# Selective-scan stage: B and C rows broadcast by DMA from a DRAM scratch tensor, and the gate multiply one scan later

## The chip, the cores and the metric

The kernel runs on one core of one Trainium2 chip. The metric is the device time of one execution in microseconds (us); the kernel before takes 1395.0 us (median of three runs, 1393.72 to 1395.22). The engines named below are PE (TensorE, matrix products), DVE (VectorE), ACT (ScalarE), POOL (GpSimd) and SP, which only starts transfers. Each works through its own program in order, and they wait for each other on semaphores.

## The reference

Two sequences of 512 tokens with 512 features pass through two layers: attention and a quantised feed-forward, then a selective state-space block ("scan") and a feed-forward with low-rank experts. The change is in the scan block, whose core is (x is the normalised input, u the convolved half of its projection, Bm and Cm have 16 columns):

```python
u = silu(conv(x @ W_in_u.T) + conv_b)                      # 1024 channels
dt, Bm, Cm = split(u @ Wx.T, [32, 48])                     # 32, 16 and 16 columns
dt, Bm, Cm = rmsnorm(dt), rmsnorm(Bm), rmsnorm(Cm)         # each with its weights
delta = softplus(dt @ Wdt.T + dt_bias)
state = exp(delta_t * A) * state + (delta_t * u_t) * B_t   # per channel, 16 states
y_t = sum over the 16 states of state * C_t
out = ((y + u * D) * silu(gate)) @ W_out.T
```

## The kernel before

Time runs along the free axis of a tile, channels lie on the 128 partitions. The scan stage has 16 blocks, k = 0 to 15: batch k // 8, channel group k % 8 of 128 channels. Each block has 8 steps p of two states each, so that 128 steps q = 8 k + p make the stage. For one step, on tiles of 128 x 1024:

- ACT writes the decays exp(delta * A) into PSUM (`decay`, L1354, twice).
- DVE multiplies delta * u by the two B rows (`times_b`, L855); for p = 3 and 7 POOL does this (`pool_times_b`, L1087).
- DVE runs the recurrence (`scan`, L869), POOL multiplies the states by the two C rows (`times_c`, L1098), and PE adds the result into one PSUM bank through an identity (`sum_states`, L1700), two steps behind.

After a block's eighth sum DVE multiplies the bank by silu(gate) (`gate`, L877); only then may PE begin the next block's sum in that bank, which it does with the product by D (L1699). PE also makes, once a block, delta's projection (`delta_in`, L1660), the gate's projection (`to_gate`, L1713) and a copy of delta * u into bank 0, from which `times_b` of the next block reads (`copy_du`, L1667). The output projection of the finished groups of channels (`out_group`, L1719) is spread over blocks 4 to 6 and 9 to 15 by a table of half steps; DVE adds its result in L884.

A multiplication by B_t or C_t needs each of 16 rows of 512 values on all 128 partitions (tiles BR and CR, one set at a time for a batch). Before, each row is made so: the normalised rows PN (`scaled_rows`, L820) are split by ACT and DVE into three bf16 parts (`split`, L1288 to L1297 and L829, L832), PE multiplies a one-hot matrix with them (`row`, L1649), and ACT copies the PSUM bank to BR or CR (`row`, L1310). There are 64 rows. 18 of batch 0 are made ahead of the scan, in the front stage; the other 14 in block 0; the 32 of batch 1 in blocks 7 to 9, where a row of BR or CR may be overwritten only after its last use in block 7. All rows after the 18th pass through one bank (MISC), one after another.

The front stage projects the input (L1615), convolves on DVE (`convolve`, L806 and L809) and applies silu on ACT (L1262), 16 times, j = 0 to 15. With j = 13 ACT also does the first softplus and the first decays.

The order on every engine is that of the program text; there is no scheduler.

## Time and profile before

| what | us |
|---|---|
| median of the runs | 1395.0 |
| profiled execution, its own time | 1396.57 |
| its span, first to last instruction | 1394.7 |
| front stage of the scan block, to the first scan | 701.5 to 789.9 |
| scan stage, 16 blocks, first scan to last scan's end | 789.9 to 1257.6 |

The profile is of one execution. A row of the timeline gives the start, the duration and the engine; the bracket at its end is the time in which the engine stood idle before it, and what ended it. Block boundaries below are the starts of the first scan of each block. A TensorE clock of 1.00 is the full 2.4 GHz, 0.50 is 1.2 GHz.

### The profile page before, as it was taken

How to read it: one execution, taken by the hardware profiler on the slowest of the kernel's cores; microseconds unless marked ns; L12 is line 12 of the kernel's file. 1: busy time of each engine (PE TensorE's matmuls, PEld its weight loads, DVE VectorE, ACT ScalarE, POOL GpSimd, SP SyncE). 2: the span in 40 equal slices, each digit the busy share in tenths (PEclk: the TensorE clock that was granted, in tenths of full speed). 3: DMA queues.
4: the chain of work that ended last, by engine and by line, in shares of the span. 5: the costliest groups of instructions: out<-in, count | busy, mean ns of one | idle time of the engine just before them, and what ended most of it. 6: DMA issues, size and time to landing. Idle time of an engine off the chain costs nothing. (4 is left out here: it accounts for less than half of the span.)

```text
span 1394.7 us, 12398 instructions
## 1 busy us (share of the span) xinstructions
PE 1186.6 (85%) x3800; PEld 510.2 (37%) x3800; DVE 1127.3 (81%) x1295; ACT 839.8 (60%) x1071; POOL 583.9 (42%) x454
## 2 busy tenths in 40 slices
PE   6768888888677899988799687799888999998998
PEld 3423333332333344433343232233323333345543
DVE  7877888885999999999566679999956999995311
ACT  1148888888798888986025786566665566642100
POOL 0266666654000000000000287998856899892000
PEclk9959999999888999999799898999978999998899
DMA  6000000000000000020000000100001002010000
GB/s 263 1 1 1 2 1 2 2 2 1 16 16 30 16 27 0 0 75 1 17 0 1 0 8 8 38 16 8 8 8 38 8 14 99 8 54 19 8 23 30
DMA packets 26256, 30.35 MB, mean 22 GB/s; under 512 B 7792, under 2 KB 16240, under 8 KB 25936
## 3 DMA queue, kind: packets, MB, share of 16 engines
q1 hardware_dynamic: 26192, 29.57, 6.4%
q8 instruction: 32, 0.52, 0.2%
q14 instruction: 32, 0.26, 0.1%
HBM read 27.33 MB, written 2.10 MB: 21 GB/s over the span
## 5 line engine op out<-in xcount | busy, mean ns | idle before, releaser
L1098 POOL TENSOR_TENSOR arena<-arena 128x1024 f32<-128x1024 f32 x128 | 301.3, 2365 | 82.3 <-DVE arena L869 64.0
L869 DVE TENSOR_TENSOR_SCAN arena<-psum,arena 128x1024 f32<-128x1024 f32 x128 | 290.6, 2279 | 5.8 <-issue 3.5
L1700 PE MATMUL psum<-arena 128*128 128x512 f32 x512 | 264.6, 630 | 14.4 <-POOL arena L1098 14.0
L1186 ACT ACTIVATE arena<-arena 128x1024 f32<-128x1024 f32 (+2 forms) x210 | 223.9, 1106 | 50.1 <-DVE arena L702 37.3
L1354 ACT ACTIVATE psum<-arena 128x512 f32<-128x512 f32 (+1 forms) x256 | 166.1, 682 | 119.3 <-DVE arena L869 118.1
L702 DVE SCALAR_TENSOR_TENSOR arena<-arena 128x1024 f32<-128x1024 f32 (+2 forms) x182 | 207.1, 1189 | 0.0
L633 DVE TENSOR_REDUCE arena<-psum 128x1 f32<-128x512 f32 x256 | 169.8, 685 | 41.5 <-PE psum L1472 39.1
L1586 PE MATMUL psum<-arena 128*128 128x512 f32 (+1 forms) x352 | 166.2, 634 | 15.9 <-ACT arena L1221 15.9
L993 POOL TENSOR_TENSOR arena<-arena 128x4 f32<-128x4 f32 x8 | 8.9, 1114 | 376.5 <-DVE arena L526 376.5
L1700 PEld LDWEIGHTS psum<-arena 128*128 128x128 f32 x512 | 99.8, 201 | 147.1 <-issue 103.5
L1137 ACT ACTIVATE arena<-psum 128x1024 f32<-128x1024 f32 x128 | 126.1, 1021 | 39.1 <-PE psum L1490 39.0
L1010 POOL TENSOR_TENSOR arena<-arena 128x1024 f32<-128x1024 f32 x42 | 98.7, 2351 | 107.1 <-ACT arena L1174 107.1
L855 DVE TENSOR_TENSOR arena<-psum,arena 128x1024 f32<-128x1024 f32 x96 | 116.4, 1213 | 16.3 <-PE psum L1667 13.8
L1472 PE MATMUL psum<-arena 96*128 96x512 bf16 x256 | 104.3, 415 | 14.1 <-DVE arena L633 13.5
L1586 PEld LDWEIGHTS psum<-arena 128*128 128x128 f32 (+1 forms) x352 | 70.3, 202 | 108.6 <-issue 88.2
L1571 PE MATMUL psum<-arena 128*128 128x512 f32 (+1 forms) x176 | 85.4, 639 | 11.7 <-issue 8.9
L1490 PE MATMUL psum<-arena 98*128 98x512 bf16 x256 | 77.9, 388 | 15.9 <-ACT arena L1137 13.8
L1087 POOL TENSOR_TENSOR arena<-arena 128x1024 f32<-128x1024 f32 x32 | 75.3, 2354 | 7.1 <-PE psum L1615 7.1
L1501 PE MATMUL psum<-arena 128*32 128x512 f32 x512 | 69.0, 610 | 0.1
L1719 PE MATMUL psum<-arena 128*128 128x512 f32 x128 | 65.3, 601 | 2.8 <-DMA arena<-w_out 2.8
L1713 PE MATMUL psum<-arena 128*128 128x512 f32 x128 | 65.6, 594 | 2.0 <-DVE arena L838 1.9
L983 DVE TENSOR_TENSOR arena<-arena,psum 128x512 f32<-128x512 f32 x8 | 5.5, 689 | 74.0 <-PE psum L1803 74.0
(163 smaller groups left out, 1601.0 us busy)
## 6 DMA issues: line engine op xcount, KB each, us to landing
arena<-w SPq DMA_DIRECT2D x20, 256.0 KB, 3.0
arena<-w_in SPq DMA_DIRECT2D x16, 256.0 KB, 2.8
arena<-w_out SPq DMA_DIRECT2D x4, 1024.0 KB, 5.7
arena<-w SPq DMA_DIRECT2D x1, 2752.0 KB, 18.2
arena<-x SPq DMA_DIRECT2D x2, 1024.0 KB, 8.9
arena<-arena SPq DMA_DIRECT2D x128, 1.0 KB, 1.7
arena<-w_in SPq DMA_DIRECT2D x1, 2048.0 KB, 8.2
arena<-lora_b SPq DMA_DIRECT2D x1, 2048.0 KB, 10.9
```

The costliest lines, as they stand in the source:

```text
L633: V.tensor_reduce(MX[:, g % 2, t, j:j + 1], bank(n % 2), AXX, ALU.max, negate=True).then_inc(max_read, 1)
L702: V.scalar_tensor_tensor(acc, mark, step, acc, ALU.mult, ALU.add).then_inc(done, 2)
L855: V.tensor_tensor(DB[:, r % 2], bank(0).unsqueeze(1).broadcast_to([P, 2, S]), BR[:, 2 * p:2 * p + 2, :], ALU.mult)\
L869: V.tensor_tensor_scan(HF_[:, q % HN, :], bank(2 + 2 * (q % 2), 2), db.rearrange("p n t -> p (n t)"), 0.0, ALU.mult, ALU.add).then_inc(sca ...
L1010: G_.tensor_tensor(dst, acc, like(ETERM[:, s % 2], EARLY[u]), ALU.add).then_inc(e_add, 1)
L1098: G_.tensor_tensor(G[q % GN], HF_[:, q % HN, :], CR[:, 2 * p:2 * p + 2, :].rearrange("p n t -> p (n t)"), ALU.mult)\
L1137: A.activation(PR[:, step % 3, 2 * q:2 * q + 2, :], bank(2 + 2 * q, 2).rearrange("p (j t) -> p j t", j=2), ACT.Exp, scale=HD ** -0.5)\
L1186: A.activation(like(MARK[:, t % NMARK], unit), src, ACT.Sign, scale=float(SIGNS[i][0]), bias=const("edge_bias", src.shape[0])[:, i:i + 1]) ...
L1354: A.activation(psum[:, at_ + h:at_ + S], D[k % 2][:, h:S], ACT.Exp, scale=AC[:, NS * (k % DC) + n:NS * (k % DC) + n + 1]).then_inc(da_done, 1)
L1472: T.matmul(bank(n % 2), QT[0:KROWS, g % 4, j, t * P:t * P + P], QT[0:KROWS, g % 4, REP, :], start=True, stop=True).then_inc(max_ps, 1)
L1586: mm = T.matmul(bank(2 + 2 * w + b)[0:n], DQT[:, h % 2, w, c, 0:n], XNT[:, c, b * S:b * S + S], start=(c == 0), stop=(c == EC - 1))
L1700: mm = T.matmul(bank(YS), ident, G[q % GN][:, h * S:h * S + S], start=False, stop=(p == PER - 1 and h == 1))
```

## The change

The rows are no longer made by PE and ACT. SP stores the normalised B and C rows of a batch in a DRAM tensor (`put_rows`, two stores of 16 x 512), waits for them, and reads each pair of rows back with a source that is the same for all 128 partitions (`spread`, 16 transfers of 128 x 1024, 512 KB each, per batch). `times_b`, `pool_times_b` and `times_c` now wait for the transfer of their pair. For batch 1 each transfer waits for the last use of the pair that it overwrites (`next_rows`). Splitting, one-hot products and copies go, on all engines. Besides, `gate` stands after the scan of p = 2 instead of p = 1.

```diff
+            def spread(buf, p, b, x, done):
+                rows = ROWS[b, x, 2 * p:2 * p + 2, :].rearrange("n t -> (n t)").unsqueeze(0)
+                sp.dma_start(buf[:, 2 * p:2 * p + 2, :].rearrange("p n t -> p (n t)"), rows.broadcast_to([P, 2 * S])).then_inc(done[p], 16)
+            def put_rows(b):
+                sp.wait_ge(pn_done, b + 1)
+                for x, a in enumerate((RK, 64)):
+                    sp.dma_start(ROWS[b, x], PN[b][a:a + NS]).then_inc(st_rows, 16)
+                sp.wait_ge(st_rows, 32 * (b + 1))
+            def next_rows(p):
+                q = BQ_ - PER + p
+                if q in BY_POOL:
+                    sp.wait_ge(dbp_done, BY_POOL.index(q) + 1)
+                else:
+                    sp.wait_ge(dbu_done, RANK[q] + 1)
+                spread(BR, p, 1, 0, ld_b)
+                sp.wait_ge(g_done, q + 1)
+                spread(CR, p, 1, 1, ld_c)
             for k in range(NK):
+                if k == 2:
+                    put_rows(0)
+                    for p in range(PER):
+                        spread(BR, p, 0, 0, ld_b)
+                        if p:
+                            spread(CR, p - 1, 0, 1, ld_c)
+                    spread(CR, PER - 1, 0, 1, ld_c)
+                if k == DC + 1:
+                    for p in range(PER - 2):
+                        next_rows(p)
                 if k >= 2:
                     sp.wait_ge(g_ps, k - 1)
                 c = k % DC
                 sp.dma_start(WG[:, k % 2], wi[:, :, DI + c * P:DI + c * P + P]).then_inc(ld_wg[k % 2], 16)
+                if k == DC + 1:
+                    for p in range(PER - 2, PER):
+                        next_rows(p)
                 if k == 4:
-                    sp.wait_ge(cs_done, NB)
+                    put_rows(1)
...
                 if k % DC == 0:
-                    dve.wait_ge(row_ev, ROW["B", k // DC, 2 * p + 1] + 1)
+                    dve.wait_ge(ld_b[p], 16 * (k // DC + 1))
...
             times_b(0)
-            dve.wait_ge(row_ev, FRONT)
-            clear(5)
...
-                if k >= 1 and p == 1:
+                if k >= 1 and p == 2:
                     gate(k - 1)
...
                     if u == 20:
-                        pe.wait_ge(row_ev, 2 * NS)
+                        pe.wait_ge(conv_done, NK)
                         mean_square(1)
-                    for i in ROW_AT.get(u, ()):
-                        row(i)
```

On VectorE, at the turn from block 2 to block 3 in the kernel before; L855 is `times_b`, L869 `scan`, L877 `gate`, L838 `delta`:

```order
L855 TENSOR_TENSOR arena<-psum,arena 128x1024
L869 SCALAR_TENSOR_TENSOR arena<-psum,arena 128x1024
L877 TENSOR_TENSOR arena<-psum,arena 128x512
L869 SCALAR_TENSOR_TENSOR arena<-psum,arena 128x1024
L855 TENSOR_TENSOR arena<-psum,arena 128x1024
L869 SCALAR_TENSOR_TENSOR arena<-psum,arena 128x1024
L838 TENSOR_TENSOR arena<-arena,psum 128x512
```

The same place in the changed kernel; L849 is `times_b`, L863 `scan`, L871 `gate`, L832 `delta`:

```order
L849 TENSOR_TENSOR arena<-psum,arena 128x1024
L863 SCALAR_TENSOR_TENSOR arena<-psum,arena 128x1024 x2
L871 TENSOR_TENSOR arena<-psum,arena 128x512
L849 TENSOR_TENSOR arena<-psum,arena 128x1024
L863 SCALAR_TENSOR_TENSOR arena<-psum,arena 128x1024
L832 TENSOR_TENSOR arena<-arena,psum 128x512
```

One scan (that of p = 2, for which POOL multiplies the next step's B rows) has moved ahead of the gate.

On TensorE, in block 8 of the kernel before; L1649 is a one-hot product for a row, L1700 a sum of states, L1660 delta's projection, L1699 the product by D that waits for the gate:

```order
L1700 MATMUL psum<-arena 128x512
L1649 MATMUL psum<-arena 128x512 x2
L1700 MATMUL psum<-arena 128x512
L1660 MATMUL psum<-arena 128x512
L1649 MATMUL psum<-arena 128x512
L1700 MATMUL psum<-arena 128x512
L1649 MATMUL psum<-arena 128x512
L1699 MATMUL psum<-arena 128x512
L1700 MATMUL psum<-arena 128x512
L1649 MATMUL psum<-arena 128x512 x2
```

The same place in the changed kernel; L1616 is a sum of states, L1582 delta's projection, L1615 the product by D, L1629 a gate product:

```order
L1616 MATMUL psum<-arena 128x512 x5
L1582 MATMUL psum<-arena 128x512
L1616 MATMUL psum<-arena 128x512
L1615 MATMUL psum<-arena 128x512
L1616 MATMUL psum<-arena 128x512 x6
L1629 MATMUL psum<-arena 128x512
```

The row products between the sums are gone; the order of the rest is as it was.

SP in the kernel before, from the first two gate weights (L482) on; L485, L488 and L491 load the output weights, L492 the experts':

```order
L482 DMA arena<-w_in 128x4x128 x5
L485 DMA arena<-w_out 128x4x512
L482 DMA arena<-w_in 128x4x128 x6
L488 DMA arena<-w_out 128x4x512
L482 DMA arena<-w_in 128x4x128 x3
L491 DMA arena<-w_out 128x4x512
L492 DMA arena<-lora_b 128x8x512
```

SP in the changed kernel; L457 stores rows, L451 broadcasts them, L485 loads gate weights, L491 and L494 output weights:

```order
L485 DMA arena<-w_in 128x4x128 x2
L457 DMA rows<-arena 16x512 x2
L451 DMA arena<-rows 128x1024 x16
L485 DMA arena<-w_in 128x4x128 x3
L457 DMA rows<-arena 16x512 x2
L491 DMA arena<-w_out 128x4x512
L485 DMA arena<-w_in 128x4x128 x4
L451 DMA arena<-rows 128x1024 x12
L485 DMA arena<-w_in 128x4x128
L451 DMA arena<-rows 128x1024 x4
L485 DMA arena<-w_in 128x4x128
L494 DMA arena<-w_out 128x4x512
```

The gate weights of blocks 2 and later, and each load of output weights, now stand behind row transfers that wait for other engines.

## Rows read from the trace of the kernel before

**Rows 1.** The page: the span of the profiled execution and its instructions.

```profile
span 1394.7 us, 12398 instructions
```

**Rows 2.** Stretches (start:end length, busy us of each engine, clock, DMA share, GB/s).

```profile
789.90:821.00 31.10, 23.75 (x51) 9.36 (x52) 25.60 (x16) 22.48 (x39) 20.62 (x10) 0.78 0.02 5
821.00:854.10 33.10, 25.70 (x53) 9.55 (x51) 28.37 (x21) 26.54 (x38) 26.62 (x12) 0.95 0.04 12
854.10:885.50 31.40, 25.09 (x47) 9.04 (x46) 30.63 (x20) 17.92 (x27) 24.64 (x12) 0.89 0.11 36
885.50:911.20 25.70, 20.90 (x45) 7.89 (x45) 25.63 (x18) 16.37 (x25) 24.44 (x12) 1.00 0.06 18
...
992.80:1024.20 31.40, 25.46 (x58) 9.42 (x56) 25.91 (x18) 20.91 (x36) 24.54 (x12) 0.89 0.02 6
1024.20:1066.60 42.40, 34.68 (x67) 12.64 (x67) 25.90 (x17) 28.71 (x45) 24.41 (x12) 0.76 0.02 7
1066.60:1098.30 31.70, 27.60 (x59) 10.88 (x58) 26.41 (x19) 16.11 (x25) 24.57 (x12) 0.95 0.14 45
```

**Rows 3.** The same view: blocks 4 to 6, then blocks 10 to 15.

```profile
911.20:992.80 81.60, 77.35 (x172) 31.99 (x171) 79.55 (x53) 49.66 (x74) 73.47 (x34) 0.98 0.03 10
1098.30:1257.60 159.30, 150.40 (x340) 62.17 (x339) 156.96 (x105) 93.03 (x138) 144.45 (x65) 1.00 0.13 43
```

**Rows 4.** Groups by line (count, busy us, mean ns, idle before and releasers).

```profile
L1098 POOL TENSOR_TENSOR arena<-arena 128x1024 f32<-128x1024 f32 x128 | 301.3, 2365 | 82.3 <-DVE arena L869 64.0 <-PE psum L1700 11.1 <-ACT arena L1310 6.8
L869 DVE TENSOR_TENSOR_SCAN arena<-psum,arena 128x1024 f32<-128x1024 f32 x128 | 290.6, 2279 | 5.8 <-issue 3.5 <-ACT psum L1354 2.2
L855 DVE TENSOR_TENSOR arena<-psum,arena 128x1024 f32<-128x1024 f32 x96 | 116.4, 1213 | 16.3 <-PE psum L1667 13.8 <-ACT arena L1310 1.3
L1310 ACT ACTIVATE arena<-psum 128x512 f32<-128x512 f32 x64 | 37.1, 593 | 30.2 <-PE psum L1649 29.2
L1649 PE MATMUL psum<-arena 80*128 80x512 bf16 x64 | 27.0, 440 | 27.1 <-ACT arena L1310 26.7 <-DVE arena L829 0.2
```

**Rows 5.** Timeline of block 8: DVE at the gate.

```profile
1040.59 0.69 DVE L877 TENSOR_TENSOR arena<-psum,arena 128x512 f32<-128x512 f32 x1 [9.36 <-PE psum L1700]
```

**Rows 6.** Timeline of the front stage, DVE and PE, and the first scan.

```profile
731.40 0.81 DVE L806 TENSOR_SCALAR arena<-psum,arena 128x512 f32<-128x512 f32 x1 [1.13 <-PE psum L1615]
735.70 0.81 DVE L806 TENSOR_SCALAR arena<-psum,arena 128x512 f32<-128x512 f32 x1 [1.13 <-PE psum L1615]
755.18 0.81 DVE L806 TENSOR_SCALAR arena<-psum,arena 128x512 f32<-128x512 f32 x1 [0.41 <-PE psum L1615]
783.97 0.81 DVE L806 TENSOR_SCALAR arena<-psum,arena 128x512 f32<-128x512 f32 x1 [8.34 <-PE psum L1615]
789.94 2.28 DVE L869 TENSOR_TENSOR_SCAN arena<-psum,arena 128x1024 f32<-128x1024 f32 x1
...
777.62 1.09 PE L1649 MATMUL psum<-arena 80*128 80x512 bf16 x2 [4.92 <-ACT arena L1310]
```

**Rows 7.** Timeline of block 1: DVE at delta.

```profile
835.92 0.69 DVE L838 TENSOR_TENSOR arena<-arena,psum 128x512 f32<-128x512 f32 x1 [2.76 <-ACT psum L1344]
```

**Rows 8.** Timeline of blocks 3 and 4: gate, product by D, copy of delta * u.

```profile
891.88 1.10 PE L1699 MATMUL psum<-arena 128*128 128x512 f32 x2 [1.73 <-POOL arena L1098]
...
916.84 0.67 DVE L877 TENSOR_TENSOR arena<-psum,arena 128x512 f32<-128x512 f32 x1
917.60 1.83 PE L1699 MATMUL psum<-arena 128*128 128x512 f32 x2 [1.72 <-POOL arena L1098]
933.11 1.02 PE L1667 MATMUL psum<-arena 128*128 128x512 f32 x2
934.17 1.22 DVE L855 TENSOR_TENSOR arena<-psum,arena 128x1024 f32<-128x1024 f32 x1 [1.01 <-PE psum L1667]
```

**Rows 9.** Issue of the last broadcast load, and a stretch while it lands.

```profile
arena<-base_b SPq DMA_DIRECT2D x1, 256.0 KB, 6.0
...
1254.00:1256.00 2.00, 2.00 (x6) 0.94 (x5) 2.00 (x2) 1.86 (x2) 2.00 (x2) 1.00 1.06 390
```

More of the change, by code:

```diff
@@ L111 @@
 GATE_U = (9, 10, 11, 13)
-FRONT = NS + 2
-ROW_J = {j: range(4 * (j - DC - 4), 4 * (j - DC - 4) + 4) for j in range(DC + 4, NK)}
-ROWS = []
-def rows():
-    r = [[("B", b, n) for n in range(NS)] for b in range(NB)]
-    c = [[("C", b, n) for n in range(NS)] for b in range(NB)]
-    ROWS.extend(r[0] + c[0])
-    for n in range(0, NS, 2):
-        ROWS.extend(r[1][n:n + 2] + c[1][n:n + 2])
-rows()
-ROW = {row: i for i, row in enumerate(ROWS)}
-ROW_AT = {}
-for i, row in enumerate(ROWS):
-    if row[1] == 0 and i >= FRONT:
-        ROW_AT.setdefault(i - FRONT, []).append(i)
-    elif row[1] == 1:
-        j, f = divmod(i - 2 * NS, 4)
-        ROW_AT.setdefault(2 * (BQ_ - PER) + 3 + int(3.1 * j + 0.8 * f), []).append(i)
 WO_GROUPS = [(0, (0, 1, 2, 3)), (0, (4, 5, 6, 7)), (1, (0, 1, 2, 3)), (1, (4, 5))]
@@ L201, in constants @@
     put("mean", mean)
-    pick = np.zeros((SP_, NS), np.float32)
-    for part in range(3):
-        pick[32 * part:32 * part + NS] = np.eye(NS)
-    put("pick", pick)
     freq = (1.0 / 10000.0 ** (np.arange(0, HD, 2, dtype=np.float32) / np.float32(HD))).astype(np.float32)
@@ L315, in build @@
         WO = at(42024, 4 * E).rearrange("p (c n) -> p c n", c=4)
[L316 to L317 removed]
+        SS, SQ, RMS = (at(42024 + S * k, S, SP_) for k in range(3))
+        ROWS = nc.dram_tensor("rows", (NB, 2, NS, S), F32, kind="Internal").ap()
         DU = at(44072, 2 * S).rearrange("p (k t) -> p k t", k=2)
         PN = [at(45096, S, SP_), at(45096 + S, S, SP_)]
[L320 removed]
         AC = at(46376, P)
@@ L820, in scaled_rows @@
                 V.scalar_tensor_tensor(PN[b], SS, LW[:, 0:1], RMS, ALU.mult, ALU.mult).then_inc(pn_done, 1)
-            def split(b, part):
-                x, last = divmod(part, 2)
-                dst, a = ((BS, RK), (CS, 64))[x]
-                src, hi, mid, res = (t[a:a + NS] for t in (PN[b], WB[:, 0], WB[:, 1], RES2))
-                if last:
-                    dve.wait_ge(mid_done, NB * b + x + 1)
-                    V.tensor_tensor(dst[64:64 + NS], res, mid, ALU.subtract).then_inc((bs_done, cs_done)[x], 1)
-                else:
-                    dve.wait_ge(hi_done, NB * b + x + 1)
-                    V.tensor_tensor(res, src, hi, ALU.subtract).then_inc(res_done, 1)
             def delta(k):
@@ L884, in add_scan @@
                 V.tensor_tensor(X[:, i, :], X[:, i, :], ps, ALU.add).then_inc(x_scan, 1)
-            dve.wait_ge(ln_tr, 3 * NT)
-            own.step(V.memset(CS, 0.0))
-            own.step(V.memset(BS, 0.0))
-            own.wait()
-            V.tensor_copy(PICK, const("pick", SP_).unsqueeze(2).broadcast_to([SP_, NS, P])).then_inc(pick_done, 1)
             clear(3)
@@ L895, in _ @@
                     scaled_rows(0)
-                for part in {DC + 2: (0,), DC + 3: (1, 2), DC + 4: (3,)}.get(j, ()):
-                    split(0, part)
+                    clear(5)
                 if j == NK - 2:
@@ L916, in _ @@
                     scaled_rows(1)
-                if 13 <= q < 21 and q % 2:
-                    split(1, (q - 13) // 2)
             statistics(3, 0)
@@ L1361, in _ @@
                     root(0)
-                for i in ROW_J.get(j, ()):
-                    row(i)
                 silu_u(j)
-                for part in {DC + 1: (0,), DC + 2: (1, 2), DC + 3: (3,)}.get(j, ()):
-                    split(0, part)
                 if j == NK - 3:
@@ L1375, in _ @@
                         decay(0, h)
-            for i in range(ROW_J[NK - 1][-1] + 1, FRONT):
-                row(i)
             A.preload_act_table_set("natural_log_exp_and_others")
-            act.wait_ge(row_ev, FRONT)
             act.wait_ge(zero_done, 2)
@@ L1384, in _ @@
                     decay(q, h)
-                for u in (2 * q - 4, 2 * q - 3):
-                    for i in ROW_AT.get(u, ()):
-                        row(i)
                 if q == 1:
                     squares(1)
-                if 12 <= q < 20 and q % 2 == 0:
-                    split(1, (q - 12) // 2)
                 if q == 11:
@@ L1670, in _ @@
                 to_u(j, 0)
-                for i in ROW_J.get(j, ())[0:2]:
-                    row(i)
                 to_u(j, 1)
@@ L1677, in _ @@
                     mean_square(0)
-                for i in ROW_J.get(j, ())[2:]:
-                    row(i)
                 if j == DC + 3:
                     delta_in(0)
-            for i in range(ROW_J[NK - 1][-1] + 1, FRONT):
-                row(i)
             pe.wait_ge(conv_done, NK - 1)
```

66 lines of the change are left out of this document (6 added, 60 removed).

## The prediction

> **What bounds the kernel now.** I read the page first for the frame (the span of 1394.7 us, [rows 1]), then the stage table by stretches, then the groups by line, and last the timeline at the places where the table shows a loss. Of the stage table the reader should take one comparison: the length of a block against VectorE's busy time in it. In block 3 the two are 25.70 and 25.63 us [rows 2]: VectorE is never idle, and its eight scans of 2.279 us and six multiplications of 1.213 us [rows 4] come to 25.5 us. That is the floor of the stage. POOL, with 24.44 us, stands close behind it, and PE has 20.90. Blocks 4 to 6 and 10 to 15 are also near the floor: 81.6 against 79.55, and 159.3 against 156.96 us [rows 3], 4.4 us idle in nine blocks.
>
> The other blocks are not. Blocks 0, 1 and 2 take 31.10, 33.10 and 31.40, and blocks 7, 8 and 9 take 31.40, 42.40 and 31.70 us [rows 2]. These are the blocks in which rows are made or split. The groups by line say how the loss arises: ACT's copies of rows are 64 of 593 ns and waited 29.2 us for PE, and PE's row products waited 26.7 us for those copies [rows 4]. The two engines hand one bank back and forth, each behind its other work, and everything that follows in PE's program is late: in block 8 the gate on VectorE stands 9.36 us waiting for the last sum [rows 5]. PE's clock there is 0.76 instead of 1.00 [rows 2], so that the sums themselves also take longer.
>
> **The change, part by part: rows out of the scan stage.** Where the row work goes I set a block to what block 3 shows plus half a microsecond for small waits, 26.2 us, and to 26.8 where one addition of the output projection is in it.
> - Block 0: 31.10 to 26.2, a gain of 4.9. Fourteen products and copies go; VectorE was busy 25.60 of the 31.10.
> - Block 2: 31.40 to 26.2, a gain of 5.2. Its VectorE time of 30.63 contains the split instructions, which go too.
> - Blocks 7 and 8: 31.40 and 42.40 to 26.2 each, gains of 5.2 and 16.2. Block 9: 31.70 to 26.8, a gain of 4.9.
> - Block 1: no gain taken. What holds it is the second batch's root and the softplus behind it, for which VectorE waits 2.76 us at delta [rows 7]. The mean square that root needs stands on PE behind the product by D, and so behind the gate, which now comes a scan (2.3 us) later. I set that against the split instructions that leave this block.
>
> Bounds of this part: below, no block under 25.7; above, a startup of block 0 and a block 9 that keep a third of their loss, 3 us more.
>
> **Rows out of the front stage.** Convolutions start every 4.29 us while nothing else is on PE (731.40, 735.70). The one for j = 11 starts at 755.18 and there are four more; with one projection of delta between them (about 0.9 us, as for any product of 512 columns) the last would start at 755.18 + 0.9 + 4 x 4.29 = 773.2 instead of 783.97, 10.8 us earlier. Most of the lateness is at one place: PE stands 4.92 us before a row product because ACT has the copy of an earlier row behind the first softplus, the first decays and a table load [rows 6]. That is the upper end, 10.8. It isn't all gained: what is late next is ACT's silu for j = 14, still behind the softplus, the decays and the table load, and the copy of delta * u that PE makes after it. The lower end is 4.9, PE's wait alone. I take 8, since the products of rows before 777.62 go as well.
>
> **The new transfers.** Each batch is 16 transfers of 512 KB, 8.4 MB. The trace has no read of one DRAM row for 128 partitions on its own, but it has one of half the size, the bias, as the last of three loads: landed 6.0 us after its issue, and while it was under way the 16 queues moved 390 GB/s [rows 9]. At that rate a batch takes 21.5 us; if each transfer stood alone and took the bias load's whole 6.0 us, 96 us. I take 21.5, as the 390 was reached with the broadcast among the loads. Batch 0: the normalised rows stand in VectorE's program ahead of the convolution for j = 10, so they are there before 755.18 [rows 6]; with 2 us for the stores (my estimate, a third of the bias load's time) the last pair lands by about 779, before the first scan at 782. Batch 1: a pair may be overwritten after its last use in block 7 and is needed one block, 26 us, later; at 1.3 us a transfer there is room for two transfers a step. So the cost is taken as nothing, covered by the six convolutions in the first case and by a whole block in the second. SP itself is not late: the gate weights and output weights behind the row transfers are needed some steps after the waits are met. An issue on SP costs no compute engine anything.
>
> **The gate one scan later.** This one I cost against the change. PE may start a block's sums only after the gate. In block 3 it stood idle 1.73 us before the product by D [rows 8]; with one more scan ahead of the gate that becomes about 3.9. What is behind it on PE is the whole next block, and the one with a date is the copy of delta * u for the following block. In block 4 the gate ends at 917.51 and this copy at 934.13, 16.6 us later; VectorE arrived 15.65 us after its gate and waited 1.01 [rows 8]. One scan of 2.3 us has now moved ahead of the gate, so VectorE arrives 13.4 us after it. The copy needs 16.6 if PE is slowed as in block 4 (its first product took 1.83 instead of 1.10 us, half clock), and about 15.0 if not: a clock of 0.98 over 81.6 us is 3.3 us at half clock, 1.6 us of lost work [rows 3, 8]. The wait is then 3.2 or 1.6 us. This holds for the blocks in which four output products lie between gate and copy, which by the table are 4, 6, 10 and 12; blocks 13 and 14 have three, the rest two or fewer, where the copy comes about 0.9 us earlier for each product that is missing and VectorE's 13.4 us nearly suffice. Four blocks make 6.4 to 12.8, with blocks 13 and 14 up to 17. On the other side, at most the 4.4 us of idle time in these blocks can be won, because the sum is always ready at a later gate. I take a loss of 8 in all, near the four blocks at 2 us.
>
> **Sum.** 8 + 4.9 + 0 + 5.2 + 5.2 + 16.2 + 4.9 = 44.4 gained, 8 lost: 36.4 us. The profiled execution would go from 1396.57 to 1360.2; it was 1.6 us above the median of the runs, so the median goes from 1395.0 to 1358.6.
>
> **Rivals.**
> 1. The gate's move costs nothing or helps. For it: a gate that comes later finds its sum ready, and PE is not the fuller engine in a clean block (20.90 of 25.70 us) [rows 2]. Against it: the date of the copy above. Then 44.4 to 48.8 us, about 1348.
> 2. PE falls to half clock at nearly every gate. For it: gaps of 1.72 and 1.73 us stood before the product by D in blocks 4 and 3, and after the one PE ran at 1.2 GHz, after the other not [rows 8]; a gap of 3.9 is longer than both. Then some 1.6 us more in ten of the blocks, a loss of 20 to 24 instead of 8: about 1372. Against it: blocks with output products fill the gap. The Trainium skill, "TensorE: Matmul & The Clock Gate", Part 1, has the throttled state as the default, released by activity; by that rule the longer gap makes this case likelier, and block 4's row agrees with it, block 3's does not yet.
> 3. The row work hides another limit, such as ACT's own chain in blocks 0 to 2 and the front, and half of those gains (9 us) and a third of those in blocks 7 to 9 don't come: about 1376. Against it: ACT is busy only 16.37 of 25.70 us in block 3 [rows 2].
> 4. On the other side: 128 reads of the same few DRAM rows don't run at 390 GB/s. The place is VectorE and POOL at the first use of each pair, in blocks 0 and 8. At 6.0 us a transfer a batch takes 96 us against some 50 us of cover (for batch 0 from 757 to the first scan and one block beyond, for batch 1 two blocks from the first release to the last need), so 46 us are lost twice, and the change is slower by 92 - 36 = 56 us, about 1451. It decides from about 4.2 us a transfer, 125 GB/s: 2 x (67 - 50) is about 36. Against it: the broadcast load above.
>
> **How the numbers follow.** Chances: the forecast 0.50 (its own range 1352 to 1365), rival 1 0.22, rival 2 0.14, rival 3 0.09, rival 4 0.05. The range of 1346 to 1374 holds the forecast, rivals 1 and 2 and leaves out most of 3 and all of 4. Within 0.2% (2.8 us), which is about what a measurement of this kernel can tell from no change, only a half-way case of rival 4 falls: 0.01. Slower 0.04, faster 0.95.
>
> **What would show it.** Block lengths by the starts of the scans: 7, 8 and 9 at 26 to 27 us, with PE's clock in block 8 near 1.00; block 2 at 26, block 1 still at 32 to 33 with VectorE waiting about 5 us at delta. The first scan at about 782 instead of 789.94. Waits of VectorE for the copy of delta * u in blocks 4, 6, 10 and 12, of 1.5 to 3 us, and no wait at the gate. The last broadcast of batch 0 landed before the first scan. The forecast is wrong if VectorE or POOL wait for transfers in blocks 0 or 8, if blocks 4 to 6 and 10 to 15 together change by less than 2 or more than 17 us, or if the first scan starts after 785.

## The result, and the profile after

The changed kernel takes 1376.8 us (median of four runs, 1376.3 to 1379.2) against 1394.4 us for the kernel before (four runs, 1393.7 to 1395.2): a ratio of 0.9877 with a 95% interval of 0.986 to 0.989. It is 17.6 us faster where 36.4 us were forecast, and its time lies above the range. The profiled execution took 1379.2 us.

First the page of the changed kernel: its span, four groups by line (count, busy us, mean ns, idle before and its releaser), and the issue row of the new transfers (count, KB each, median us to landing).

```profile
span 1377.4 us, 12174 instructions
...
L1084 POOL TENSOR_TENSOR arena<-arena 128x1024 f32<-128x1024 f32 x128 | 299.2, 2354 | 76.4 <-PE psum L1616 44.3
L863 DVE TENSOR_TENSOR_SCAN arena<-psum,arena 128x1024 f32<-128x1024 f32 x128 | 288.8, 2276 | 2.4 <-POOL arena L1071 2.4
L1616 PE MATMUL psum<-arena 128*128 128x512 f32 x512 | 270.0, 648 | 6.9 <-POOL arena L1084 6.7
...
L849 DVE TENSOR_TENSOR arena<-psum,arena 128x1024 f32<-128x1024 f32 x96 | 116.6, 1216 | 21.0 <-PE psum L1589 19.7
...
arena<-rows SPq DMA_DIRECT2D x32, 512.0 KB, 7.5
```

The instructions of the row work are gone (12,398 to 12,174). The multiplications by B (L849, before L855) now wait 19.7 us for PE's copy of delta * u, where they waited 13.8 us [rows 4]. PE's sums over the states (L1616) have a mean of 648 ns; with the gate at its old place it is 613 (the run of the rows alone, below). No group of VectorE or POOL names a transfer as its releaser, so the broadcasts stayed under cover. All 16 of the first batch had landed at 780.3 us, 5.3 us ahead of the first scan.

Then the stretches, cut at the first scan of each block (start:end length, busy us of PE, PE's weight loads, VectorE, ACT and POOL, clock, DMA share, GB/s): blocks 0 to 3, then 7 to 9, then blocks 4 to 6 and 10 to 15 as one row each.

```profile
785.50:812.40 26.90, 20.09 (x41) 8.13 (x40) 25.16 (x16) 16.37 (x25) 20.79 (x10) 0.87 0.03 10
812.40:846.60 34.20, 28.89 (x51) 10.34 (x49) 26.60 (x19) 20.20 (x28) 25.06 (x12) 0.80 0.03 8
846.60:873.70 27.10, 22.83 (x44) 8.79 (x43) 25.75 (x18) 16.54 (x25) 23.55 (x12) 0.81 0.03 7
873.70:900.90 27.20, 23.69 (x47) 9.36 (x48) 25.75 (x18) 16.35 (x25) 24.42 (x12) 0.87 0.16 52
...
989.40:1017.20 27.80, 23.90 (x48) 9.57 (x47) 25.78 (x18) 16.81 (x26) 24.23 (x12) 0.88 0.64 225
1017.20:1045.30 28.10, 23.78 (x48) 9.30 (x48) 25.83 (x17) 16.90 (x26) 24.48 (x12) 0.88 0.34 104
1045.30:1072.10 26.80, 24.49 (x56) 10.01 (x55) 26.36 (x18) 15.03 (x23) 24.52 (x12) 1.00 0.12 42
...
900.90:989.40 88.50, 81.20 (x171) 33.66 (x172) 79.71 (x53) 48.94 (x72) 73.97 (x34) 0.92 0.03 9
1072.10:1244.80 172.70, 155.85 (x335) 64.66 (x334) 157.98 (x104) 92.21 (x136) 144.30 (x65) 0.94 0.12 40
```

Against [rows 2] and [rows 3] the reader should see two opposite movements. Where row work stood, blocks are shorter: block 0 by 4.2 us, 2 by 4.3, 7 by 3.6, 8 by 14.3 and 9 by 4.9. Where none stood, blocks are longer: 4 to 6 by 6.9 us and 10 to 15 by 13.4, and block 3, which had been at the floor, by 1.5. Block 1 is longer by 1.1, although its split instructions are gone. In all these longer stretches the clock is lower than before (0.92 for 0.98 in blocks 4 to 6, 0.94 for 1.00 in 10 to 15, 0.87 for 1.00 in block 3, 0.80 for 0.95 in block 1). Together with the front (first scan 785.5 for 789.9, of which 3.6 us were lost in unchanged stages ahead of it, so that the front itself gained 8.0) and a tail behind the last scan that was 4.4 us shorter (last section), the blocks make up the 17.3 us by which the spans differ.

Two places show where the lengthening arises. The first is block 4; the rows are from the timelines of VectorE and PE (start, us, engine, line, [idle before <-releaser]).

```profile
908.70 0.67 DVE L871 TENSOR_TENSOR arena<-psum,arena 128x512 f32<-128x512 f32 x1
909.47 2.04 PE L1615 MATMUL psum<-arena 128*128 128x512 f32 x2 [3.19 <-issue]
922.81 0.69 DVE L878 TENSOR_TENSOR arena<-arena,psum 128x512 f32<-128x512 f32 x1 [2.75 <-PE psum L1635]
926.04 1.02 PE L1589 MATMUL psum<-arena 128*128 128x512 f32 x2
927.10 1.22 DVE L849 TENSOR_TENSOR arena<-psum,arena 128x1024 f32<-128x1024 f32 x1 [1.41 <-PE psum L1589]
```

The gate (L871) no longer waits, but PE stood idle 3.19 us ahead of the product by D (L1615), and the pair of products there took 2.04 us, half clock, where it took 1.10 in block 3 before [rows 8]. VectorE then waited twice: 2.75 us at an addition of the output projection (L878), 1.41 us for the copy of delta * u (L849). From the gate's end (909.28, at the start of the next instruction) to the copy's arrival are 17.8 us; VectorE without its waits would have been there after 17.8 - 2.75 - 1.41 = 13.6.

The second place is block 1: PE, ACT and VectorE.

```profile
821.01 2.05 PE L1615 MATMUL psum<-arena 128*128 128x512 f32 x2 [2.87 <-POOL arena L1084]
824.56 1.89 PE L1572 MATMUL psum<-arena 80*80 80x512 f32 x2
826.49 0.68 ACT L1261 ACTIVATE arena<-psum,arena 80x512 f32<-80x512 f32 x1 [5.46 <-PE psum L1572]
831.04 0.66 ACT L1296 ACTIVATE psum<-psum,arena 128x512 f32<-128x512 f32 x1
831.80 0.69 DVE L832 TENSOR_TENSOR arena<-arena,psum 128x512 f32<-128x512 f32 x1 [7.56 <-ACT psum L1296]
```

The product for the second batch's mean square (L1572) stands on PE behind the product by D and so behind the gate. ACT waits 5.46 us for it at the root (L1261), softplus (L1296) stands behind the root, and VectorE waits 7.56 us at the addition of delta (L832), where it was 2.76 us [rows 7].

### The profile page after: what moved, and what is told of

It reads as the page before. It is cut to its first block and busy times, and to the rows that moved or that the text cites. A ratio compares the mean times of both kernels' runs of the same rounds, so it can differ in the third digit from the quotient of the medians.

```text
span 1377.4 us, 12174 instructions
## 1 busy us (share of the span) xinstructions
PE 1170.4 (85%) x3736; PEld 503.2 (37%) x3736; DVE 1116.8 (81%) x1284; ACT 795.5 (58%) x991; POOL 581.4 (42%) x454
## 5 line engine op out<-in xcount | busy, mean ns | idle before, releaser
L863 DVE TENSOR_TENSOR_SCAN arena<-psum,arena 128x1024 f32<-128x1024 f32 x128 | 288.8, 2276 | 2.4 <-POOL arena L1071 2.4
L1616 PE MATMUL psum<-arena 128*128 128x512 f32 x512 | 270.0, 648 | 6.9 <-POOL arena L1084 6.7
L1526 PE MATMUL psum<-arena 128*128 128x512 f32 (+1 forms) x352 | 164.1, 627 | 17.4 <-ACT arena L1207 17.3
L1616 PEld LDWEIGHTS psum<-arena 128*128 128x128 f32 x512 | 103.8, 208 | 156.7 <-issue 130.7
L849 DVE TENSOR_TENSOR arena<-psum,arena 128x1024 f32<-128x1024 f32 x96 | 116.6, 1216 | 21.0 <-PE psum L1589 19.7
L1511 PE MATMUL psum<-arena 128*128 128x512 f32 (+1 forms) x176 | 86.9, 647 | 11.9 <-issue 8.9
L1629 PE MATMUL psum<-arena 128*128 128x512 f32 x128 | 66.3, 600 | 1.9 <-DVE arena L832 1.9
L1635 PE MATMUL psum<-arena 128*128 128x512 f32 x128 | 65.6, 603 | 2.3 <-DMA arena<-w_out 2.3
## 6 DMA issues: line engine op xcount, KB each, us to landing
arena<-w SPq DMA_DIRECT2D x1, 2752.0 KB, 17.8
```

What stands on the lines that cost most here:

```text
L849: V.tensor_tensor(DB[:, r % 2], bank(0).unsqueeze(1).broadcast_to([P, 2, S]), BR[:, 2 * p:2 * p + 2, :], ALU.mult)\
L863: V.tensor_tensor_scan(HF_[:, q % HN, :], bank(2 + 2 * (q % 2), 2), db.rearrange("p n t -> p (n t)"), 0.0, ALU.mult, ALU.add).then_inc(sca ...
L1526: mm = T.matmul(bank(2 + 2 * w + b)[0:n], DQT[:, h % 2, w, c, 0:n], XNT[:, c, b * S:b * S + S], start=(c == 0), stop=(c == EC - 1))
L1616: mm = T.matmul(bank(YS), ident, G[q % GN][:, h * S:h * S + S], start=False, stop=(p == PER - 1 and h == 1))
```

## The experiments

Theory A: the rows' removal came in full, and the gate's move cost far more than the 8 us taken for it. Rival B: the row work hid another limit, and its removal is worth only about 18 us. Once A held, the question was by which way the gate's move costs so much.

"Scan stage" below is the time from the start of the first to the start of the last of the 128 scans in the profiled execution: 465.4 us in the kernel before, 456.9 in the changed one. It leaves out what varies ahead of and behind the stage. Block lengths are worked out in the same way, from the starts of every eighth scan. Each run's ratio is to runs of the kernel before on the same chip.

### Rows alone

```diff
-                if k >= 1 and p == 2:
+                if k >= 1 and p == 1:
                     gate(k - 1)
```

> The changed kernel with the gate put back to one scan earlier (behind the second scan of the next block, as in the kernel before), so that only the rows come in the new way. Theory A, that the removal of the row work came as forecast and that the gate's move is what was given back: 1350 us, between 1345 and 1356, with blocks 4 to 6 back at about 81.6 us and blocks 10 to 15 at about 159.3 us. Rival B, that the row work was hidden by another limit and its removal is worth only what was measured: about 1376 us, with blocks 4 to 6 at 88 us whatever the gate's place.

Measured: 1349.8 us (1344.5 to 1352.7), a ratio of 0.9652 (0.9625 to 0.9679). Scan stage 426.1 us. Its stretches are block 2, blocks 4 to 6 and blocks 10 to 15:

```profile
840.10:865.80 25.70, 20.91 (x45) 7.88 (x45) 25.63 (x17) 16.37 (x25) 24.42 (x12) 1.00 0.04 13
...
891.60:971.50 79.90, 75.64 (x172) 31.32 (x171) 79.35 (x54) 49.66 (x74) 73.49 (x34) 1.00 0.04 13
1051.10:1212.10 161.00, 152.11 (x340) 62.63 (x339) 157.07 (x105) 93.03 (x138) 144.51 (x65) 0.99 0.13 42
```

Blocks 4 to 6 take 79.9 and 10 to 15 take 161.0 us, together 240.9, which is what [rows 3] add up to (81.6 + 159.3). Each of the two differs by 1.7 us, and most of that is the product by D: in block 4 it ran at full clock here (1.10 us) and at half clock before (1.83), in block 12 the other way round (2.00 and 1.10). Block 2 stands at the floor of 25.7 us, and the clock is back at 0.99 to 1.00. Theory A holds and B falls: without the gate's move the rows are worth 39.3 us in the scan stage alone.

### The gate's move alone

```diff
-                if k >= 1 and p == 1:
+                if k >= 1 and p == 2:
                     gate(k - 1)
```

(in the kernel before)

> The kernel before with its gate one scan later and nothing else changed. Theory A: slower by 18 to 28 us, so 1412 to 1422 us; blocks 4 to 6 go from 81.6 to about 88 us and blocks 10 to 15 from 159.3 to about 172 us. A milder form of A, if the blocks whose gate waited for TensorE anyway (7 to 9) take the move for nothing: about 1410 us. Rival B: no change, 1394 us, within 3 us.

Measured: 1418.6 us (1413.8 to 1422.6), a ratio of 1.0149 (1.012 to 1.0178), so about 21 us slower. Blocks 4 to 6 and 10 to 15:

```profile
915.90:1004.50 88.60, 81.33 (x171) 33.78 (x172) 79.82 (x54) 49.03 (x74) 74.13 (x34) 0.92 0.03 9
1108.60:1283.30 174.70, 156.72 (x335) 65.22 (x334) 157.99 (x104) 92.26 (x136) 144.28 (x65) 0.94 0.12 39
```

These stretches are 7.0 and 15.4 us longer than [rows 3], at the same lower clocks of 0.92 and 0.94 as in the changed kernel. Blocks 7 to 9 take 32.0, 42.5 and 29.7 us, 1.3 us less in sum than before: in blocks 8 and 9 the gate had waited for PE anyway (9.36 and 5.23 us), and a later place was free. Block 2 even falls by 3.5 us, from 31.4 to 27.9. There two of VectorE's split instructions (L832, L829) took 2.35 and 2.36 us in the kernel before, while POOL was at a multiplication, and 0.68 and 0.69 us here, where POOL stood idle as they started: 3.3 of the 3.5 us. So the move costs 23.8 us in the scan stage of the kernel before and 30.8 us (456.9 - 426.1) once the rows are gone. Of the 7 us between, blocks 7 to 9 make 4.4 and block 2 makes 4.9; the others go the other way by 2.2 in sum.

### The gate one scan earlier still

```diff
+                if k >= 1 and p == 1:
+                    gate(k - 1)
                 scan(q)
...
-                if k >= 1 and p == 2:
-                    gate(k - 1)
```

> The changed kernel with the gate ahead of the second scan of the next block, one scan earlier than in the kernel before and two earlier than in the changed one. Theory A says that each scan of delay costs TensorE's copy of delta*u its date; if that still binds at the old place, this gains once more, some 3 to 8 us below the run with the gate at the old place (about 1345 us). Its limit: the gate may not start ahead of the last output product of its block, so if VectorE then waits for TensorE at the gate for 0.5 to 1.5 us in each of 15 blocks, the run comes out 8 to 20 us above the one with the gate at the old place (about 1360 to 1370 us). Rival B: 1376 us, as the changed kernel.

Measured: 1373.4 us (1368.8 to 1375.8), a ratio of 0.9815 (0.9787 to 0.9842); scan stage 450.7 us. The group of the gate in the scan stage:

```profile
L871 DVE TENSOR_TENSOR arena<-psum,arena 128x512 f32<-128x512 f32 x15 | 10.4, 692 | 28.1 <-PE psum L1616 28.1
```

VectorE now stands 28.1 us in 15 gates for PE's last sum. The limit named in the expectation decided, and at 1.9 us a gate it was dearer than the 0.5 to 1.5 expected. The old place is between two losses: one scan earlier costs 24.6 us of scan stage, one later 30.8.

### The gate half a step later (a miss of design)

```diff
+                if k >= 1 and p == 2:
+                    gate(k - 1)
                 scan(q)
...
-                if k >= 1 and p == 2:
-                    gate(k - 1)
```

> The changed kernel with the gate half a step earlier: ahead of the third scan of the next block and not behind it, so one multiplication (1.2 us) behind the old place. If the loss grows with each us of delay, 1.2 of the 3.5 us of delay gives a third of the loss: about 1358 us. If there is slack at first and then a step (the copy's date against VectorE's need), about 1351 us. If VectorE only has to be past the second scan for TensorE to run dry, it is the whole loss: 1376 us.

Measured: 1350.3 us (1348.5 to 1353.2), a ratio of 0.9688 (0.9661 to 0.9715); scan stage 426.0 us. The run can't decide what it was meant to decide: the fourth pair of each block is multiplied on POOL, so no multiplication of VectorE stands between the two places and the order is that of the rows alone. It is a repetition of that run, and shows how well the times repeat: 1349.8 and 1350.3 us, and scan stages of 426.1 and 426.0 us.

### The gap ahead of the gate filled in four blocks

```diff
+                    if p == 0 and k in (2, 3, 7, 8):
+                        pe.wait_ge(rr_done, NB)
+                        if k > 6:
+                            pe.wait_ge(x_scan, TS_)
+                        for f in range(4):
+                            T.matmul(bank(MISC), ident, XNT[:, 0, 0:S], start=True, stop=True)
```

> The changed kernel with four added 512-column products, whose results are not used, on TensorE in the gap ahead of the product that waits for the gate, in blocks 2, 3, 7 and 8 alone. It tells apart two reasons for which the copy of delta*u is late behind a later gate. If it is the low clock after the gap (the product behind the gate takes 2.0 us at 1.2 GHz and 1.1 us at 2.4 GHz), those four blocks fall from 27.1, 27.2, 27.8 and 28.1 us to about 26 us and the product behind the gate takes 1.1 us there; the whole is about 1370 us. If it is the late start alone, the product still takes 1.1 us where the engine was kept busy but the blocks stay at 27 to 28 us, and the whole is 1376 us; if the added work itself delays the products behind it, the four blocks lengthen by up to 2 us each, 1380 to 1385 us.

Measured: 1369.6 us (1368.0 to 1372.0), a ratio of 0.9801 (0.9774 to 0.9828). The four blocks, and the product by D of block 3 from PE's timeline:

```profile
843.70:869.40 25.70, 24.41 (x52) 10.09 (x52) 25.63 (x17) 16.29 (x25) 23.81 (x12) 0.93 0.03 10
869.40:895.10 25.70, 25.14 (x56) 9.96 (x56) 25.63 (x17) 16.29 (x25) 24.99 (x12) 1.00 0.17 55
...
983.20:1009.00 25.80, 25.09 (x57) 9.96 (x56) 25.73 (x18) 16.15 (x25) 24.51 (x12) 1.00 0.73 243
1009.00:1036.40 27.40, 24.33 (x56) 9.83 (x55) 25.66 (x17) 17.48 (x27) 24.37 (x12) 1.00 0.37 134
```

```profile
878.00 1.10 PE L1621 MATMUL psum<-arena 128*128 128x512 f32 x2
```

With more work on PE, blocks 2, 3, 7 and 8 fall from 27.1, 27.2, 27.8 and 28.1 us to 25.7, 25.7, 25.7 and 27.5, which are the lengths of the run of the rows alone (25.7, 25.7, 25.7, 27.5). The gate is as late as in the changed kernel; what differs is the clock (0.93 to 1.00 for 0.81 to 0.88) and the product by D (1.10 for 2.05 us). In these four blocks, which have no output products between the gate and the copy, the low clock is therefore the whole of the loss. The other side of it stands in the run of the rows alone. In its blocks 3 and 7 the product by D also ran at half clock (2.04 and 1.95 us), and both stayed at 25.7 us: VectorE, a scan further from its need, found the copy ready. In block 12, which has four output products behind the gate, the half clock (2.00 us) had its price there too: VectorE waited 1.01 us for the copy, and the block took 27.4 us where the kernel before, at full clock, took 26.3. How long the low clock lasts counts as well: in those blocks 3 and 7 the copy started 12.0 and 12.1 us behind the product by D, at a block clock of 0.93, and in block 3 of the changed kernel 13.1 us, at 0.87. A half clock alone needn't cost; it does where it lasts and the late gate or the output products have used up the slack.

### The gap filled in eight blocks

```diff
-                    if p == 0 and k in (2, 3, 7, 8):
+                    if p == 0 and k in FILL:
                         pe.wait_ge(rr_done, NB)
-                        if k > 6:
-                            pe.wait_ge(x_scan, TS_)
+                        if FILL[k]:
+                            pe.wait_ge(x_scan, FILL[k])
...
+FILL = {2: 0, 3: 0, 4: 0, 6: 3, 7: 4, 8: 4, 10: 6, 12: 8}
```

> As the run with four added products (results not used) ahead of the gate's product in blocks 2, 3, 7 and 8, and the same in blocks 4, 6, 10 and 12, where in the changed kernel four output products stand on TensorE between the gate and the copy of delta*u; those four blocks took 30.7, 31.5, 30.3 and 30.4 us. If the low clock behind the gate is the greater part of their excess over 26 to 27 us, they fall by 2.5 to 4 us each and the whole is about 1357 us; if the queue of output products is, a warm clock takes 1.6 us off the copy's date and they fall by 1 to 2 us each, the whole about 1364 us; if the clock has no part in them, they stay and the whole is 1369 us.

Measured: 1368.9 us (1367.4 to 1371.3), a ratio of 0.9821 (0.9793 to 0.9848); scan stage 447.0 us, against 450.2 with four blocks filled. Blocks 4, 6, 10 and 12 take 27.9, 29.6, 29.6 and 28.9 us, 2.8, 2.0, 0.7 and 1.5 less than in the changed kernel; blocks 11 and 14, which were not filled, gave 3.1 of it back. Neither expectation was met as a whole: the blocks fell as with a queue behind the gate and a clock on top of it, but the time did not move: against the run with four blocks filled, 3.2 us less of scan stage meet a tail that is 4.6 us longer, as the router's products behind the scan took 6.6 us more in this profile than in that one (last section). Block 4 shows the queue at full clock (VectorE and PE):

```profile
900.43 0.67 DVE L872 TENSOR_TENSOR arena<-psum,arena 128x512 f32<-128x512 f32 x1
901.20 1.10 PE L1622 MATMUL psum<-arena 128*128 128x512 f32 x2 [0.49 <-POOL arena L1085]
911.78 0.69 DVE L879 TENSOR_TENSOR arena<-arena,psum 128x512 f32<-128x512 f32 x1
916.07 1.22 DVE L850 TENSOR_TENSOR arena<-psum,arena 128x1024 f32<-128x1024 f32 x1 [1.41 <-PE psum L1590]
```

The product by D takes 1.10 us, the wait at the addition (L879) of 2.75 us is gone, and the copy still comes 1.41 us late: 15.05 us behind the gate's end at 901.02, against 17.8 at half clock.

### Output products out of the way

```diff
+WO_U = {(g, t): WO_FROM[g] + WO_STEP[g] * t for g, t in WO_TILES}
+WO_U.update({(0, 0): 76, (0, 1): 92, (0, 2): 108, (0, 3): 124, (1, 2): 172})
...
-        WO_AT.setdefault(WO_FROM[g] + WO_STEP[g] * t + i, []).append((g, t, c))
+        WO_AT.setdefault(WO_U[g, t] + i, []).append((g, t, c))
```

(the additions on VectorE follow the same table; no added products in this run)

> The changed kernel, with five of the sixteen sets of four output products issued later, so that in blocks 4, 6 and 10 none stands between the gate and the copy of delta*u (they come behind that copy); blocks 11 to 15 keep theirs. If the queue on TensorE behind the gate is what lengthens those blocks, block 4, 6 and 10 fall from 30.7, 31.5 and 30.3 us to 27 to 28 us, as blocks 2 and 3 have without output products, while blocks 12 and 14 stay at 30 us: the whole about 1367 us. If it is the output products' mere presence in a block (their additions on VectorE, 0.66 us each, and waits at them), the time moves along with them and the whole is 1376 us.

Measured: 1371.8 us (1369.2 to 1374.1), a ratio of 0.9836 (0.9808 to 0.9863); scan stage 453.0 us. Blocks 4, 6, 10 and 12:

```profile
899.90:927.10 27.20, 23.70 (x47) 9.45 (x48) 25.72 (x17) 15.20 (x25) 24.07 (x11) 0.87 0.01 4
955.10:982.90 27.80, 25.56 (x55) 10.57 (x54) 26.41 (x19) 16.27 (x25) 24.46 (x12) 0.94 0.04 10
...
1068.90:1095.60 26.70, 24.46 (x53) 10.19 (x52) 26.32 (x19) 15.50 (x25) 23.58 (x12) 0.94 0.01 3
1125.00:1155.70 30.70, 25.59 (x52) 10.63 (x52) 26.40 (x18) 16.56 (x25) 24.36 (x12) 0.89 0.27 97
```

Block 4, 6 and 10 fall by 3.4, 3.8 and 3.6 us to 27.2, 27.8 and 26.7, and block 12, whose output products stayed, keeps 30.7. The queue behind the gate is real. But blocks 5, 8, 9 and 11 take 1.7, 1.6, 1.9 and 1.6 us more, and so most of it is given back. In blocks 5, 8 and 11 VectorE waits 1.0 to 1.3 us more at the additions of output products than in the changed kernel, and in block 9 it waits 2.28 us at the gate, where it was 0.37.

### The root out of block 1's chain

```diff
-                if q == 11:
+                if q == 13:
                     A.preload_act_table_set("natural_log")
                     root(1)
...
-                if q == 12:
+                if q == 14:
                     scaled_rows(1)
```

> The changed kernel with one more edit: ScalarE takes the root of the second batch's mean square two scans later, behind the two steps of softplus that it stood ahead of, and VectorE its scaled rows two scans later. Theory: in block 1 the later gate holds up TensorE's product for the mean square, which stands right behind the product that waits for the gate; the root waits for it on ScalarE, softplus behind the root, and VectorE's addition of delta for softplus, 7.56 us. With the root out of that chain the addition waits for about 0 to 1 us, block 1 falls from 34.1 us to about 27 us and the whole from 1377 to about 1370 us. Rival: the delay comes by another way (the low clock on the products for delta themselves), block 1 stays at 33 to 34 us and the whole at 1377 us.

Measured: 1369.7 us (1364.9 to 1372.1), a ratio of 0.9825 (0.98 to 0.985); scan stage 447.3 us. The addition of delta in block 1:

```profile
819.72 0.66 DVE L832 TENSOR_TENSOR arena<-arena,psum 128x512 f32<-128x512 f32 x1
```

The wait of 7.56 us is gone and block 1 falls from 34.1 to 28.5 us. Blocks 2, 3 and 4 fell by 1.4, 1.2 and 1.1 us besides; in blocks 2 and 4 the product by D now ran at full clock (1.10 and 1.14 us). In block 3 it ran at half (2.05 us), but the block's clock was 0.93 in place of 0.87, the copy started 11.9 us behind it in place of 13.1, and VectorE didn't wait. That the root brought these three gains isn't shown.

### Both remedies at the late gate

The edits of the last run and of the gap filled in eight blocks together.

> Both remedies on the changed kernel: the added products (results not used) in blocks 2, 3, 4, 6, 7, 8, 10 and 12 and the later root. If the low clock, the queue of output products and the root's chain are the whole of what the later gate costs, the blocks add up: block 1 at 27 to 28 us and the others as with the added products alone, together 1362 to 1364 us, and what is left against 1350 us is the output products' queue in blocks 4, 6, 10 to 12 and 14 (10 to 14 us). Rival: the waits shift from one block to the next and the sum stays at 1369 us.

Measured: 1355.5 us (1354.9 to 1364.8), a ratio of 0.9743 (0.9708 to 0.9777). Scan stage 437.3 us: of the 30.8 us that the gate's move costs, 19.6 are gone with the gate where it was. What is left against the run of the rows alone, 11.2 us, lies in blocks 4, 6, 10, 11, 12, 14 and 15 (1.6, 2.3, 2.3, 1.5, 0.5, 3.6 and 1.5 us more, less 1.9 in blocks 1 and 13), all of them blocks with output products. Block 1 keeps its whole gain of 5.6 us and seven of the eight filled blocks stay where they were (block 12 falls by 1.0 more), so the two remedies add up, and the rival, that the waits only shift, falls. That the sum comes so near the two single gains (9.9 and 9.6 us) is partly luck: without the filling the later root's other 4.0 us lay in blocks 2 to 4, and with it they lie in blocks 11, 12 and 14, where the clock was higher than in the run with eight blocks filled (1.00, 1.00 and 0.94 for 0.94, 0.94 and 0.89).

### A version for use

Two runs with the gate at its old place, on top of the rows. The first has the later root, and five sets of output products moved as above:

> The changed kernel with the gate back at the old place, the second batch's root of the mean square two scans later on ScalarE (behind the two steps of softplus that it stood ahead of) with its scaled rows two scans later, and five sets of output products behind the copy of delta*u as in the run that moves them. Theory: the wait of 2.76 us at the addition of delta in block 1 goes (block 1 from 29.5 to 26.7 us) and blocks 4, 6 and 10 lose up to 1 us each: 1345 us against 1350 us with the gate's place alone put back. Rival: three table loads of 1.28 us stand in ScalarE's way in block 1 wherever the root is, and the wait moves to the next scans: 1350 us.

Measured: 1353.6 us (1345.2 to 1355.2), a ratio of 0.969 (0.9657 to 0.9723); scan stage 429.4 us. Block 1 came down to 27.5 us as expected, but against the rows alone blocks 7, 8, 9 and 11 rose by 1.5, 1.5, 1.7 and 2.4 us: moving the output products costs here too. The second leaves them:

> The changed kernel with the gate at its old place and the later root, output products unmoved. Theory: block 1 falls from 29.5 to about 27.5 us, as in the run that also moved output products, and all other blocks stay: 1347.5 us against 1350 us. Rival: the root's three table loads cost the later scans as much: 1350 us.

Measured: 1349.9 us (1342.0 to 1350.1), a ratio of 0.9675 (0.9651 to 0.9699); scan stage 423.8 us, block 1 at 27.4 us. By the scan stage it is 2.3 us better than the rows alone; the times, 1349.9 and 1349.8 us, don't show it. Both versions without the gate's move are faster than the two kernels of this case, by about 23 and 27 us than the changed one.

## Why the prediction was wrong, by its own steps

**Right but for block 1: the rows.** The terms for the blocks were 4.9, 0, 5.2, 5.2, 16.2 and 4.9 for blocks 0, 1, 2, 7, 8 and 9, 36.4 in all. The run of the rows alone has them at 26.9, 29.5, 25.7, 25.7, 27.5 and 26.4 us, gains of 4.2, 3.6, 5.7, 5.6, 15.0 and 5.3, 39.4 in all. The surplus is block 1, where nothing was taken. The front gained the 8 us of the sum. Without the gate's loss the forecast would have been 1395.0 - 44.4 = 1350.6 us; the run took 1349.8. So close a hit is partly luck: on its chip the kernel before took 1397.9 us, so the gain was 48.1 us.

**Right: the transfers.** 32 broadcasts at a median of 7.5 us to landing, with 225 GB/s in block 7 and 104 in block 8, and no wait for them on any compute engine. Rival 4 falls, and with the rows rival 3. The rate of 390 GB/s taken from [rows 9] was reached where nothing held the transfers up: between 760 and 775 us the queues moved 386 GB/s, and the first batch's 16 transfers took 24.2 us from the first issue to the last landing, 21.5 by the prediction. In block 7 each transfer waited for the last use of its pair, and the cover was a whole block.

**Wrong: the price of the gate's move.** The step said 8 us, with 17 as the upper end. The scan stage puts it at 30.8 us. With that in the sum, the 39.4 us of the blocks, the 8.0 of the front and the 4.4 of the tail, less 30.8 and the 3.6 lost ahead of the front, give back 17.4 us, and the spans differ by 17.3. The step had the right place and the right mechanism in it: the copy of delta * u as the work with a date, 15.0 us behind the gate at full clock (measured 15.05 in block 4 with its gap filled) against VectorE's 13.4 (measured 13.6). Its sum failed in three ways:
- The low clock was priced as a bound for the four blocks with output products, 1.6 us each. It came in blocks 1 to 4, 6 to 8 and 12, where the product by D took 2.04 or 2.05 us, and in block 4 put the copy at 17.8 us instead of the 16.6 taken from [rows 8]. Filling the gap in eight blocks took 9.9 us off the scan stage with the root in its place (456.9 to 447.0) and 10.0 with the later one (447.3 to 437.3). This was rival 2, which was given 0.14; it should have been the forecast, since [rows 8] already held a half clock behind a gap of 1.72 us and the prediction itself set the new gap at about 3.9 us (3.1 and 3.2 were measured in blocks 3 and 4). Its figure for the rival, 1372 us, is within 5 us of the time, but partly by luck: it counted 12 to 16 us for the clock where the filling gives 9.9, and left out the two points that follow.
- Block 1 was set at nothing, the later gate against the split instructions that leave. The prediction named the chain (mean square behind the product by D) and even the wait (about 5 us at delta, measured 7.56), but did not price it: with the rows gone the block falls to 29.5 us with the gate at its old place and is 34.1 with the late gate, 4.7 us, against the 3.6 that the rows gave it. The run with the later root took 9.6 us off the scan stage, 5.6 of them in block 1, where the chain stands.
- The queue of output products was priced at 8 us by the wait for the copy alone. Late output products also arrive late at VectorE's additions, which waited 11.9 us in the changed kernel's scan stage and not at all there in the run of the rows alone. What is left with both remedies, 11.2 us, is the best figure for this part, and an upper one: blocks 14 and 15, with 5.1 of it, were not filled and ran at clocks of 0.94 and 0.93.

The signs by which the text itself said it would be wrong were met: blocks 4 to 6 and 10 to 15 changed by 20.3 us, above the 17 named. The first scan came at 785.5, past the 785 named, but 3.6 us of that arose in unchanged stages.

**Open.** Why the clock fell at some gates and not at others isn't settled (last section), nor how the remaining 11.2 us divide between the queue of output products and the clock. Two blocks that did not lengthen can be read from the traces. In block 5 the product by D ran at full clock (1.10 us) and the copy started 11.2 us behind it, in time. In block 13 VectorE waits 1.24 us for the copy at its end, but no longer the 2.22 us at the gate that it waits there in the run of the rows alone, and the block is 0.98 us shorter (28.26 for 29.24 us).

## What to carry to other kernels

An instruction that another engine waits for should stand where its input just arrives: here one scan earlier made VectorE wait 28 us at the gate, and one scan later made PE wait and everything behind PE late, which cost 31 us. When a change lengthens another engine's idle gap, look for the clock of the first products behind the gap in the profile before, and price the slower clock in every block in which the gap grows. An instruction moved later carries with it all that stands behind its waiter in program order, such as the mean square of another batch; follow each of them to its date.

## What the runs showed of the hardware

PE's clock can be down behind an idle time of a few us, and work whose results nobody uses kept it up. In the changed kernel the product by D took 2.04 to 2.08 us behind idle times of 2.2 to 4.2 us in nine blocks. It took 1.10 us in block 5, behind 1.54 us, but also in block 11, behind 2.19 us, and 1.12 us in block 14, behind 3.00 us, where the clock fell just behind it (0.94 over the block, 1.00 in blocks 5 and 11): the gap's length alone doesn't decide. Four added products in the gap brought it to 1.02 to 1.10 us in all four blocks, and the kernel with more work was 7 us faster. The Trainium skill, "TensorE: Matmul & The Clock Gate", Part 1, has the throttled clock as the default state that activity releases. By that rule filling the gap should help, and this case's traces agree, with the blocks' clock at 0.93 to 1.00 in place of 0.81 to 0.88.

Broadcasts from DRAM rows to 128 partitions, queued one behind another, moved 386 GB/s between 760 and 775 us. That is close to the 390 GB/s of [rows 9], where a broadcast was one of three loads.

The clock also differs behind the scan stage. The router's 64 products (L1690) in the changed kernel and in the run of the rows alone:

```profile
L1690 PE MATMUL psum<-arena 128*128 128x80 f32 x64 | 7.3, 276 | 0.8 <-ACT arena L1105 0.8
```

```profile
L1690 PE MATMUL psum<-arena 128*128 128x80 f32 x64 | 13.9, 422 | 0.8 <-ACT arena L1105 0.8
```

They took 7.3 us at 2.4 GHz and 13.9 us at 1.2 GHz, with the same code and the same 0.8 us of idle time before them. They took 13.9 us in the profiles of the kernel before and of all five kernels with the gate at its old place or earlier, and 7.3 us with the late gate in all but the one with eight gaps filled; what decides it isn't shown. The tail behind the last scan differs by less, 132.4 to 132.7 us for 135.4 to 137.3, as with the late gate the products start some 2 us later. Executions differ ahead of the scan block too: its front stage started 698.0 to 705.7 us into the profiles, behind stages that are the same in all these kernels. The execution of 1342.0 us of the version with the later root, whose other runs took 1348.2 to 1350.1, had its router at 13.9 us and its front at 698.0. A single profile must be read with this in mind.
